# Weight places freed by piece, gathers started after the real tiles, turned recurrence weights, and unread products in TensorE's pauses

## The edit

Pieces 0 and 1 (for the up products) of an expert's weights are split once the last up product of expert e-2 is done, piece 2 once its last down product is; the round-by-multiply of piece 0 becomes a copy. GpSimd's gathers wait for the stores of real tiles only, VectorE's adds for all; both back buffers lie outside the weight places. The recurrence's weights come from the host as one array, already turned; a first part is loaded into `raw` and the rest after the last down product, and they are split by ScalarE (high) with GpSimd and VectorE (low), with no transposes. `keep_busy` puts bf16 products whose results nobody reads into TensorE's stream, in the decoders' norms and behind the router's counts.

```diff
+    def keep_busy(self, bank, count):
+        moving = self.ones16[:, :].unsqueeze(1).broadcast_to([P, BANK // P, P])
+        for _ in range(count):
+            self.nc.tensor.matmul(self.psum[:, bank, :], self.ident16[:, :], moving, start=True, stop=True)
...
     def tensor(self, pe):                      # Norm
         c = self.core
+        if self.gain is not None:
+            c.keep_busy(3, 62 if self.pairs_of_norms else 20)
         for t in range(NT if self.turned else 0):
...
+        if self.gain is not None:
+            c.keep_busy(5, 14)
...
         i.then_inc(self.counted, 1)            # SparseRouter.tensor
+        c.keep_busy(6, 112)
...
-        v.tensor_scalar(self.ends[:, :], self.tiles[0:1, 2, :], float(STEPS * self.nth), None, ALU.add)
+        last, before = self.tiles[0:1, 2, :], STEPS * self.nth
+        v.tensor_scalar(self.ends[:, 0:E], last, float(before), None, ALU.add)
+        v.tensor_scalar(self.ends[:, E:2 * E], last, 2.0, float(2 * before), ALU.mult, ALU.add)
+        for k in range(2):
+            i = v.tensor_scalar(self.ends[:, 2 * E + k:2 * E + k + 1], last[:, E - 1:E], float(before + 1 - k), None, ALU.add)
+        settled(i)
+        settled(v.tensor_scalar(self.ends[:, 2 * E:], self.ends[:, 2 * E:], 1, None, ALU.arith_shift_right))
+        v.tensor_scalar(self.ends[:, 2 * E:], self.ends[:, 2 * E:], 4, None, ALU.logical_shift_left)
...
-        self.back = [core.xn, self.wts.hi[:, 0, 0:NT * C].bitcast(F32).rearrange("p (t n) -> p t n", n=C)]
+        self.back = [core.xn, core.hres]
...
+        def after(sem, n, high):               # SparseReluMixture.gpsimd
+            pool.wait_ge(sem, pool.value_load(self.router.ends[0:1, n:n + 1], min_val=1, max_val=high))
+            round_part(c, self.mark[:, :], c.ones[:, :]).then_inc(self.marked, 1)
+            self.marks += 1
+            pool.wait_ge(self.marked, self.marks)
...
-            if e >= 2:
-                pool.wait_ge(self.down_done,
-                             pool.value_load(self.router.ends[0:1, e - 2:e - 1], min_val=1, max_val=self.end))
...
-                hi = round_part(c, w.hi, raw) if j == 0 else g.tensor_copy(w.hi, raw)
-                hi.then_inc(self.split_hi, 1)
+                if e >= 2 and j == 0:
+                    after(self.up_ready, E + e - 2, 2 * self.end)
+                if e >= 2 and j == 2:
+                    after(self.down_done, e - 2, self.end)
+                g.tensor_copy(w.hi, raw).then_inc(self.split_hi, 1)
...
-            pool.wait_ge(self.y_stored[k], 16 * ((self.end + 1 - k) // 2))
+            after(self.y_stored[k], 2 * E + k, 16 * ((self.end + 1 - k) // 2))
+        pool.wait_ge(self.half_added, self.nth + 1)
...
         store(self.end - 1)                    # SparseReluMixture.scalar
+        if self.follow:
+            self.follow.split_high(act)
...
+        for k in range(2):                     # SparseReluMixture.vector, before the adds
+            dve.wait_ge(self.y_stored[k], 16 * ((self.end + 1 - k) // 2))
...
+        sp.dma_start(raw[:, 0:self.AHEAD], w["turned"][:, 0:self.AHEAD]).then_inc(self.ahead_loaded, 16)
+        sp.wait_ge(self.prev.down_done, self.prev.end)
+        sp.dma_start(self.rest[:, :], w["turned"][:, self.AHEAD:]).then_inc(self.loaded, 16)
...
+    def split_high(self, act):
+        a, n = self.core.nc.scalar, 0
+        for piece in range(2):
+            act.wait_ge(*((self.ahead_loaded, 16), (self.loaded, 16 * self.LOADS))[piece])
+            for to, raw in self.parts(piece):
+                a.activation(to.hi[:, :, :], raw.rearrange("p (k n) -> p k n", k=to.hi.shape[1]),
+                             ACT.Copy).then_inc(self.wT_hi, 1)
+
+    def split_low(self, eng, ops, piece):      # GpSimd piece 0, VectorE piece 1
+        before = 0 if piece == 0 else len(self.parts(0))
+        for n, (to, raw) in enumerate(self.parts(piece)):
+            eng.wait_ge(self.wT_hi, before + n + 1)
+            ops.tensor_tensor(to.lo[:, :, :], raw.rearrange("p (k n) -> p k n", k=to.hi.shape[1]), f32(to.hi[:, :, :]),
+                            ALU.subtract).then_inc(self.wT_split[piece], 1)
...
-        pe.wait_ge(self.loaded, 16 * self.LOADS)      # GatedRecurrence.tensor
-        for n, (to, at, blocks, width) in enumerate(self.units):
-            ge(pe, self.wT_split, n - 1)
-            for src, r0, rows in blocks:
-                i = nc.tensor.transpose(c.psum[:, self.T_BANK + n % 2, r0:r0 + rows], src, c.ident[0:rows, 0:rows])
-            i.then_inc(self.wT_ready, 1)
-        pe.wait_ge(self.wT_split, len(self.units))
         pe.wait_ge(*self.norm.ready)
+        pe.wait_ge(self.wT_split[0], len(self.parts(0)))
...
         pe.wait_ge(self.hp_split, len(halves))
+        pe.wait_ge(self.wT_split[1], len(self.parts(1)))
...
+                setup.blank(sp, mixed)         # behind setup.blank(sp, scattered)
```

More of the change, by code:

```diff
@@ L109, in __init__ @@
         self.families = {}
+        self.steps_taken = {}
         self.norm_sems = [self.sem("norm_" + n) for n in
@@ L142, with __init__ @@
 class Norm:
-    def __init__(self, core, name, src, src_ready, gain=None, rows=None):
+    def __init__(self, core, name, src, src_ready, gain=None, rows=None, second=False):
+        self.pairs_of_norms = second
         self.core, self.src, self.src_ready, self.gain = core, src, src_ready, gain
@@ L247, in __init__ @@
         s, self.nth = core.family("router0" if shared else "router1")
-        self.step = core.sem(name + "_step")
+        self.step, self.kind = s("step"), "router0"
         self.logits_ready, self.shifted, self.exp_ready, self.done = s("logits"), s("shifted"), s("exp"), s("done")
@@ L279, in vector @@
         c, v = self.core, self.core.nc.vector
-        steps = [0]
+        steps = c.steps_taken.setdefault(self.kind, [0])
         def settled(i):
@@ L1119, in __init__ @@
         self.plan = core.sb(name + "_plan", [1, 3 * STEPS], I32)
-        self.ends = core.sb(name + "_ends", [1, E], I32)
+        self.ends = core.sb(name + "_ends", [1, 2 * E + 2], I32)
         self.row = core.sb(name + "_row", [P, 4, NT])
@@ L1136, in __init__ @@
         s, self.nth = core.family("sparse_router")
-        self.step = core.sem(name + "_step")
+        self.step, self.kind = s("step"), "sparse_router"
         self.logits_ready, self.shifted, self.exp_ready = s("logits"), s("shifted"), s("exp")
@@ L1262, in __init__ @@
         self.scattered, self.mixed = scattered, mixed
+        self.wts = core.split(name + "_wts", [P, 2, 3 * self.PIECE])
         self.router = SparseRouter(core, name + "_r", norm, core.router1, core.router1_split)
-        self.wts = core.split(name + "_wts", [P, 2, 3 * self.PIECE])
+        self.follow = None
         self.xg = core.sb(name + "_xg", [P, 2, C])
@@ L1280, in __init__ @@
         self.down_done, self.y_ready, self.y_stored = s("down"), s("y"), [s("y0"), s("y1")]
+        self.marked, self.marks = s("marked"), self.nth * (2 * (E - 2) + 2)
         self.fetched, self.added, self.half_added = [s("fetched0"), s("fetched1")], s("added"), s("half_added")
-        self.back = [core.xn, self.wts.hi[:, 0, 0:NT * C].bitcast(F32).rearrange("p (t n) -> p t n", n=C)]
+        self.back = [core.xn, core.hres]
+        self.mark = core.sb(name + "_mark", [P, 1])
         self.raw_free = [(self.split_done, self.pieces.stop)]
@@ L1302, in gpsimd @@
                 if self.nth == 0:
-                    pool.wait_ge(c.blank_done, 16 * Setup.BLANKS)
+                    pool.wait_ge(c.blank_done, 2 * 16 * Setup.BLANKS)
                 for t in range(NT):
@@ L1497 @@
     OUT_BANK = 4
+    AHEAD = (KC + 10) * R
+    WIDTH = (KC + NR * TAPS + 2 * NR) * R + NR * C
     def __init__(self, core, name, w, norm, prev):
         self.core, self.w, self.norm, self.prev = core, w, norm, prev
[L1501 to L1508, removed]
         self.w1T = core.split(name + "_w1T", [P, KC, R])
@@ L1513, in __init__ @@
         self.w2T = core.split(name + "_w2T", [P, NR, C])
+        self.rest = core.sb(name + "_rest", [P, self.WIDTH - self.AHEAD])
+        self.col = core.sb(name + "_col", [P, 6, NR])
+        self.tmp = core.sb(name + "_tmp", [P, 6, NR])
+        self.b2 = core.sb(name + "_b2", [P, C])
         self.hp = core.split(name + "_hp", [P, NR, B * LP])
-        self.hf = self.raw_conv[:, 0, 0:2 * BANK].rearrange("p (s n) -> p s n", s=2)
-        self.states = self.raw_conv[:, 1:3, 0:T]
+        self.hf = core.sb(name + "_hf", [P, 2, BANK])
+        self.states = core.sb(name + "_states", [P, 2, T])
         self.hc = core.sb(name + "_hc", [P, NR, T])
@@ L1522, in __init__ @@
         s = lambda n: core.sem(f"{name}_{n}")
-        self.loaded = s("loaded")
-        self.wT_ready, self.wT_hi, self.wT_split = s("wT"), s("wT_hi"), s("wT_split")
+        self.loaded, self.ahead_loaded = s("loaded"), s("ahead")
+        self.wT_hi, self.wT_split = s("wT_hi"), [s("wT_split0"), s("wT_split1")]
```

(49 more changed lines are left out.)

## The computation

```python
def moe(h, gate_w, w1, w2, w3):             # in the decoder; E, F, TOPK = 8, 1024, 2
    t = h.reshape(-1, hd)
    probs = softmax(t @ gate_w)
    topw, topi = top_k(probs, TOPK)
    topw = topw / sum(topw)
    combine = zeros((T, E)).at[arange(T)[:, None], topi].add(topw)
    up = einsum('th,ehf->etf', t, w1)
    gated = relu(up) * einsum('th,ehf->etf', t, w3)
    down = einsum('etf,efh->eth', gated, w2)
    return einsum('eth,te->th', down, combine)

def recurrence(x, w1, b1, conv_w, conv_b, wa, ba, wx, bx, lam, w2, b2):   # R = 320
    h = silu(einsum('bld,rd->blr', x, w1) + b1)
    hc = conv(h, conv_w, taps=4, dilation=2, padding=3) + conv_b
    r, i = sigmoid(hc @ wa.T + ba), sigmoid(hc @ wx.T + bx)
    log_a = -8.0 * r * softplus(lam)
    b = sqrt(max(1 - exp(2 * log_a), 0)) * (i * hc)
    h = associative_scan(a=exp(log_a), b=b)
    return einsum('blr,dr->bld', h, w2) + b2
```

## Where the time went without the edit

| what | value |
|---|---|
| median of 3 runs | 2323.04 us (2321.59 to 2324.91) |
| profiled execution, its own time | 2323.96 us |
| profiled execution, span | 2322.0 us |
| mean granted TensorE clock | 0.909 |
| TensorE busy | 1925.6 us, 83% |
| VectorE busy | 1213.8 us, 52% |
| GpSimd busy | 1068.1 us, 46% |
| ScalarE busy | 982.4 us, 42% |
| chain that ended last | PE 56%, DVE 16%, ACT 12%, POOL 8%, issue 6%, DMA 1% |
| TensorE's waits for a norm's rows (line 223) | 116.8 us in 16 waits |
| TensorE's waits for the first sorted rows (line 1342) | 28.3 and 28.4 us |

### Its profile

One profiled execution on the slowest core, in us unless ns is written; L12 is line 12 of the kernel. 1 busy time (PEld: TensorE's weight loads), 2 busy tenths in 40 slices (PEclk: granted clock), 3 DMA queues, 4 the chain that ended last, 5 costly groups with the idle time before them and its releaser, 6 DMA issues.

```text
span 2322.0 us, 35814 instructions
## 1 busy us (share of the span) xinstructions
PE 1925.6 (83%) x11550; PEld 1652.3 (71%) x11550; DVE 1213.8 (52%) x2678; ACT 982.4 (42%) x2888; POOL 1068.1 (46%) x722
## 2 busy tenths in 40 slices
PE   4998799978995999997398992994899998289993
PEld 3997688867994787775387781663777876277773
DVE  5445788765445777776332223216577776422222
ACT  1332355532333677775032221333677766222221
POOL 8201654446003555544767703012555543677732
PEclk9998999988997999998598995895999999589997
DMA  4100001012000000010334304000000001234411
GB/s 116 42 0 14 23 24 62 20 39 77 0 0 18 12 23 11 11 41 19 118 120 146 117 21 115 1 0 7 23 13 12 23 5 37 82 125 134 150 43 62
DMA packets 93783, 110.78 MB, mean 48 GB/s; under 512 B 17760, under 2 KB 81568, under 8 KB 93664
## 3 DMA queue, kind: packets, MB, share of 16 engines
q1 hardware_dynamic: 77344, 88.75, 12.3%
q10 hardware_dynamic: 13248, 12.06, 1.6%
q0 software_dynamic: 3072, 8.39, 1.1%
HBM read 94.89 MB, written 14.29 MB: 47 GB/s over the span
## 4 chain that ended last, share of the span: by engine, by line
PE 56%; DVE 16%; ACT 12%; POOL 8%; issue 6%; DMA 1%; SPq 1%; DVEq 0%; ACTq 0%; POOLq 0%
PE psum L76 17%; PE psum L78 16%; PE psum L77 16%; ACT d1a_pr L974 3%; ACT d2a_pr L974 3%; DVE d2a_pT_lo L1062 1%; DVE d1a_pT_lo L1062 1%; PE psum L1362 1%; POOL scattered L1306 1%; PE psum L421 1%; POOL d2m_wts_lo L1321 1%; POOL d1m_wts_lo L1321 1%; DVE stats L164 1%; PE psum L850 1%; DVE xn L182 1%
## 5 line engine op out<-in xcount | busy, mean ns | idle before, releaser
L501 DVE SCALAR_TENSOR_TENSOR s_h<-s_silu,s_r_combine,psum 128x176 f32<-128x176 f32 x192 | 76.2, 398 | 173.9 <-ACT s_silu L472 173.7
L730 POOL TENSOR_TENSOR d2a_pr<-d2a_pr,d2a_col 128x512 f32<-128x512 f32 x64 | 93.9, 1467 | 154.3 <-DVE d2a_col L1087 154.3
L730 POOL TENSOR_TENSOR d1a_pr<-d1a_pr,d1a_col 128x512 f32<-128x512 f32 x64 | 93.9, 1467 | 154.3 <-DVE d1a_col L1087 154.3
L472 ACT ACTIVATE s_silu<-psum 128x176 f32<-128x176 f32 x192 | 60.9, 317 | 224.7 <-PE psum L78 185.2
L76 PE MATMUL psum<-s_wa_lo,xnT_hi 128*128 (+1 forms) x384 | 126.7, 330 | 12.0 <-DVE s_h L501 12.0
L223 PE MATMUL psum<-ident,xn 128*128 128x128 f32 x128 | 31.8, 427 | 116.8 <-DVE xn L182 73.7
L77 PE MATMUL psum<-s_wa_hi,xnT_lo 128*128 (+1 forms) x384 | 125.4, 326 | 0.0
L78 PE MATMUL psum<-s_wa_hi,xnT_hi 128*128 (+1 forms) x384 | 125.3, 326 | 0.0
L1462 DVE TENSOR_TENSOR d1m_hf<-psum,d1m_relu 128x512 f32<-128x512 f32 x46 | 31.8, 692 | 169.3 <-ACT d1m_relu L1413 169.3
L1462 DVE TENSOR_TENSOR d2m_hf<-psum,d2m_relu 128x512 f32<-128x512 f32 x46 | 31.8, 692 | 169.0 <-ACT d2m_relu L1413 169.0
L974 ACT ACTIVATE d1a_pr<-psum,d1a_col 128x128 f32<-128x128 f32 (+1 forms) x256 | 104.2, 419 | 36.4 <-DVE d1a_col L1068 35.5
(11 more groups left out here) (492 smaller groups left out, 7328.7 us busy)
## 6 DMA issues: line engine op xcount, KB each, us to landing
raw<-in_L_ffn_w SPq DMA_DIRECT2D x48, 1024.0 KB, 5.0
raw<-in_L_ffn_wq SPq DMA_DIRECT2D x16, 256.0 KB, 2.9
raw<-in_L_ffn_wo SPq DMA_DIRECT2D x16, 256.0 KB, 2.7
d1m_xg<-scattered ACTq DMA_DIRECT2D x23, 128.0 KB, 2.1
mixed<-d1m_y ACTq DMA_DIRECT2D x23, 128.0 KB, 1.7
d2m_xg<-scattered ACTq DMA_DIRECT2D x23, 128.0 KB, 2.0
mixed<-d2m_y ACTq DMA_DIRECT2D x23, 128.0 KB, 1.7
raw<-in_L_ffn_Wg SPq DMA_DIRECT2D x16, 176.0 KB, 2.4
```

The source lines that it names most:

```text
L472: a.activation(self.silu[:, p, :], c.psum[:, self.UP_BANK + p, 0:F0], ACT.Silu).then_inc(self.silu_ready, 1)
L501: v.scalar_tensor_tensor(self.h[:, t % 2, p * F0:(p + 1) * F0], self.silu[:, p, :], self.router.combine[:, (i - self.first) * 2 + p, t:t + 1],
L730: gp.tensor_tensor(p, p, self.col[:, u % self.SLOTS, 3, :].unsqueeze(2).broadcast_to([P, HG, k]), ALU.mult).then_inc(self.p_ready, 1)
```

## On the chip

The edit saved 4.6% of the run time.

The changed kernel takes 2216.28 us (median of 4, 2215.86 to 2218.53) against 2323.64 us: a ratio of 0.9541, 95% interval 0.9524 to 0.9557, or 107.4 us less. The forecast was 2210 us, within 2182 to 2245.

| stretch | before, us | after, us | difference |
|---|---|---|---|
| all ahead of the first decoder | 702.1 | 704.5 | +2.4 |
| first decoder, attention (d1a) | 387.1 | 384.1 | -3.0 |
| first decoder, mixture (d1m) | 333.4 | 298.7 | -34.7 |
| recurrence (rg) | 173.8 | 150.3 | -23.5 |
| second decoder, attention (d2a) | 387.2 | 383.9 | -3.3 |

A forecast was written before the change was run, and what follows sets the result against it. TensorE was taken to starve in the two sparse mixtures, behind them and at the recurrence's start. Gains of 44 + 38 + 22 + 16 = 120 us, less a little, gave 2210 us, range 2182 to 2245.

The forecast's parts named there:

- Weight places: In each mixture, TensorE's three waits for GpSimd's low halves (16.4 us) and slow clock behind them go: about 22 us, 44 in all.
- Gathers: After each mixture's last store: three padded tiles (28 us) cover 20.5 us of gathers; 19 us each, 38 in all.
- Adds then end near 1403.5: Behind a mixture, VectorE's final adds end near 1403.5 instead of 1422.6, as padded tiles cover the gathers: 19 us.
- Recurrence: At the recurrence's start, the 25 us transposing stretch and 9.7 us load wait disappear: 22 us gained of 32.
- taking back 10: In the recurrence, 10 of 32 us given back: ScalarE and VectorE splits come ahead of other steps, TensorE starts cold.
- Unread products: In pauses before logits and first up products, added products (0.21 us each) bring full clock: 8 us a decoder, 16 in all.
- a little: Unsized deduction from the 120 us sum, for overruns, extra marks and contention.
- The way to slower that the forecast feared: Unread products at half clock add 36 us twice, places and gathers gain nothing, recurrence gains 22: 2373 us; slower 0.03.

## Review

### Why the prediction was right in sign and size, and what it missed

The main cause of the 107.4 us is that waits which ended on GpSimd went away in the two sparse mixtures: those of VectorE's final adds for the gathers, and those of TensorE for the low halves of the weights. With the gathers alone made to wait again for all 23 tiles' stores the kernel was 38.4 us slower than the changed one. With each expert's weight places alone freed by its last down product again it was 30.2 us slower. With the unread products alone taken out it was 14.4 us slower, and with the recurrence's weights alone loaded late and transposed by TensorE again 13.2 us slower. That is 96.2 us, each of the four uncertain by some 6 us by the intervals. Counted in the traces, from the start of the first decoder to the end, the four differences are 46.1, 37.3, 16.0 and 17.6 us, together 117 of 107.9. So the four parts account for the change within the spread of the runs, and no run shows how much of it a fifth part has. The copy in place of a multiply is the likeliest one: it was kept when the places were put back, and the stalls were then 11.9 us a mixture against 16.4 in the kernel before. That was read from the waits; the copy was not run alone.

Point by point:

- Weight places, forecast 22 us a mixture. From the first sorted rows to the last store's issue the first mixture fell from 250.9 to 227.5 us, 23.4 us, of which some 2 belong to the clock of the first up products. Stalls of 16.4 us and the half clock behind them (some 2 us each) are gone: right.
- Gathers, forecast 19 us in each mixture, 38 in all. From the last store to the last add the second mixture fell from 27.9 to 8.4 us, 19.5: right. The tiles behind the last real one did cover the gathers: GpSimd started them with four stores still to come in the first mixture and three in the second, and they were out 12.9 and 3.5 us ahead of the last store. The first fell from 27.5 to 17.1 us, 10.4: this is the step that failed. "Adds then end near 1403.5" took the adds to start 2 us after the last store and to run at their own 0.41 us each. In fact GpSimd's split of the recurrence's weights, a 6.9 us subtraction of 128x3200 that the same change had moved there, held them: eight adds took 7.2 us instead of 3.3, and beside the new loads, one of 1.7 MB and 16 small ones, the adds began 6.7 us after the store's issue and not 2 us. With these loads held back until the stores had landed, the adds began at once, but the eight took 10.6 us, and the mixture was 0.3 us shorter. With the recurrence's weights loaded late and transposed again, neither happened, and it was 7.3 us shorter.
- Recurrence, forecast 22 us after taking back 10. It fell by 23.5 us. The taking back was needed: from the rows' last low part to the first silu it is now 11.4 us against 4 from the last transposed weights before. Of it 4.4 us come from one VectorE split that takes 5.5 us beside GpSimd's addition of b2 where the next one of its size takes 1.15. The forecast gave the order of the work as the reason, and left out this hold.
- Unread products, forecast 16 us; their removal cost 14.4. They take about 0.22 us each at full clock (62 in 13.6 us, forecast 0.21). The 112 behind the router's counts took 26.7 us, 2.7 more than forecast, as the first 4.9 us of them ran at the half clock; they still end 1.0 us ahead of the first sorted rows, and the logits and first up products run at 1.00 instead of 0.50.
- Not in the sum: the norm ahead of each mixture became 4.5 us longer. The copy of the first weight piece takes 1.9 us where the multiply took 3.6, so GpSimd's next subtraction fell on two tiny VectorE steps (3.10 and 1.80 us instead of 0.24 and 0.17). Part came back, since in the kernel before the router's subtraction was the one that was held, 1.63 us instead of 0.22. With the multiply put back there, the two steps were short and the router's subtraction took 4.47 us instead: the mixture stayed at 299.0 us.

The forecast was a sum of four gains, 120 us, less "a little" for contention and the like, which came to some 7 us; 107.4 us were measured, so 13 had to come off. What the sum lacked is worth 15 by the traces: about 9 us at the end of the first mixture and, with the router's 1.4 back, 3 ahead of each mixture. The 2 us by which that is too much are within the spread of the runs. That the total came out near the forecast is in part luck, as the allowance named contention but no place for it. The way to slower that the forecast feared, unread products that all run at the half clock and overrun their pauses, did not come up (its count of 208 a decoder should have been 222).

The Trainium skill, page "SBUF — State Buffer", section "Who interferes with whom", has a rule that bears on these holds: a VectorE instruction with two SBUF inputs contends with a GpSimd instruction that reads SBUF, the port pair that they share is an exclusive lock, and issue order decides which of the two blocks. The traces here agree: the 128x8 step began 1.4 us into a GpSimd subtraction and ended 0.02 us after it, and the statistics (one input) beside GpSimd's work on the same weights kept their 2.71 us.

### What to carry to other kernels

When work is moved to GpSimd or made shorter there, list the VectorE instructions with two SBUF operands that it will now run beside, and count for each the rest of the GpSimd instruction that is running when it begins, not its own length alone. Where a pipeline has padded steps at its end, gate the work behind it on the last real step: here that was the largest single gain (38.4 us when it alone was taken back), at the price of two waits on a count that GpSimd reads at run time. A low granted clock is worth repairing only where the engine works at the low level on the path; the mean clock over the run was no measure of the time: without the unread products it lost 0.029 of the 0.046 it had risen, for 14.4 of 107.4 us.

### What the runs showed of the hardware

- A VectorE step of 128x8 with both operands in SBUF, 0.17 us alone, took 3.10 us, and one of 128x64 took 4.47 us, each until the end of a GpSimd subtraction already running. With the multiply put back the first of the norm's two steps began 0.2 us ahead of the multiply's end and took 0.25 us, and the second began in the 0.08 us between that end and the next subtraction and took its 0.17 us.
- A 128 KB store issued 0.4 us behind a 1.7 MB load, with 16 small loads issued after that one, released its reader in 6.7 us; with all these loads held back behind it, in 1.9 us.
- With the unread products taken out the mean granted clock fell from 0.955 to 0.926 and the time rose by 0.65%. The Trainium skill, page "TensorE: Matmul & The Clock Gate", section "What's actually happening", says that the throttled state is the default and activity releases it. The trace agrees: after 5.6 us without products ahead of the rows, the transposes ran at 0.50 although unread products at 1.00 had stood before that pause.
